# Gating and splitting of the expert weights on GpSimd: whole tensors before, pieces of 512 columns begun step by step after

**Profile.** The page is one execution under the profiler, slowest core; times in us unless marked ns, Lnnn a source line. Parts: engine busy times, 40 slices in busy tenths (PEclk is TensorE's granted clock), DMA queues, the critical chain, the costliest instruction groups (busy, mean ns, idle before and its releaser), DMA issues.

```text
span 302.2 us, 5015 instructions; the slowest of 8 cores (297.3 to 302.2 us)
## 1 busy us (share of the span) xinstructions
PE 272.4 (90%) x1427; PEld 229.5 (76%) x1427; DVE 220.3 (73%) x384; ACT 177.6 (59%) x226; POOL 71.7 (24%) x64
## 2 busy tenths in 40 slices
PE   1397789999999999999999949599999999999986
PEld 1275579998878888888888738378888889997666
DVE  2588965576877778868888898978888654476871
ACT  3476626556665666667566524257567677764671
POOL 5159963570000000000001999600000000000210
PEclk9999979999999999999999988979999999999999
DMA  6940000000000000000075000000000000000000
GB/s 79 301 92 3 0 0 2 0 4 0 0 2 1 0 2 1 0 2 0 0 220 201 0 0 2 0 0 0 2 1 0 4 0 2 0 2 1 0 3 18
DMA packets 3586, 7.16 MB, mean 24 GB/s; under 512 B 588, under 2 KB 1896, under 8 KB 3176
## 3 DMA queue, kind: packets, MB, share of 16 engines
q1 hardware_dynamic: 3560, 6.84, 8.4%
HBM read 6.69 MB, written 0.13 MB: 23 GB/s over the span
## 4 chain that ended last, share of the span: by engine, by line
PE 76%; DVE 9%; issue 8%; ACT 3%; DMA 2%; DVEq 0%; SPq 0%; POOL 0%; ACTq 0%; POOLq 0%
PE psum L1147 10%; PE psum L1282 9%; PE psum L1283 9%; PE psum L1281 9%; PE psum L1323 9%; PE psum L1313 9%; PE psum L1314 9%; DVE p_low L356 3%; DMA x<-x_dram 2%; PE psum L1221 2%; DVE max_parts L812 2%; PE psum L1078 2%; PE psum L1209 1%; PE psum L1066 1%; PE psum L1072 1%
## 5 line engine op out<-in xcount | busy, mean ns | idle before, releaser
L812 DVE TENSOR_REDUCE max_parts<-psum 128x1 f32<-128x512 f32 x128 | 86.8, 689 | 37.0 <-PE psum L1147 34.2
L638 ACT ACTIVATE probs<-psum 128x1024 f32<-128x1024 f32 x63 | 64.7, 1027 | 78.2 <-PE psum L1283 63.7
L356 DVE TENSOR_TENSOR p_low<-probs,p_high 128x1024 fp32r<-128x1024 f32 x58 | 86.5, 1492 | 10.3 <-ACT p_high L643 9.5
L643 ACT CAST p_high<-probs 128x1024 fp32r<-128x1024 f32 x63 | 66.1, 1050 | 8.8
L1281 PE MATMUL psum<-q_high,zt_high 128*128 128x512 f32 (+1 forms) x160 | 60.2, 377 | 0.0
L1282 PE MATMUL psum<-q_low,zt_high 128*128 128x512 f32 (+1 forms) x160 | 56.3, 352 | 0.0
L1283 PE MATMUL psum<-q_high,zt_low 128*128 128x512 f32 (+1 forms) x160 | 56.2, 352 | 0.0
L1147 PE MATMUL psum<-zt_high,q_high 128*128 128x512 f32 x128 | 52.1, 411 | 3.8 <-DVE max_parts L812 3.5
L1313 PE MATMUL psum<-p_high,zv_high 128*128 128x512 f32 (+1 forms) x160 | 54.6, 353 | 0.0
L1314 PE MATMUL psum<-p_high,zv_low 128*128 128x512 f32 (+1 forms) x160 | 54.4, 352 | 0.0
L1323 PE MATMUL psum<-p_low,zv_high 128*128 128x512 f32 (+1 forms) x160 | 41.3, 356 | 3.5 <-DVE p_low L356 3.5
(11 more groups left out here) (148 smaller groups left out, 289.0 us busy)
## 6 DMA issues: line engine op xcount, KB each, us to landing
w<-w_dram SPq DMA_DIRECT2D x3, 1024.0 KB, 11.6
x<-x_dram SPq DMA_DIRECT2D x4, 256.0 KB, 7.5
wk<-wk_dram SPq DMA_DIRECT2D x2, 256.0 KB, 7.9
wq_t<-wq_t_dram SPq DMA_DIRECT2D x2, 256.0 KB, 8.3
wv<-wv_dram SPq DMA_DIRECT2D x1, 512.0 KB, 9.8
wout_pairs<-wout_dram SPq DMA_DIRECT2D x2, 256.0 KB, 9.1
wmod<-wmod_dram SPq DMA_DIRECT2D x1, 256.0 KB, 7.5
wmod<-wmod_dram SPq DMA_DIRECT2D x1, 128.0 KB, 3.0
```

Source lines behind the costliest of these rows:

```text
L356: engine.tensor_tensor(p_low[:, s % SLOTS, :], probs[:, s % 2, :], p_high[:, s % SLOTS, :].bitcast(F32), ALU.subtract).then_inc(low_ok[by], 1)
L638: act.activation(probs[:, s % 2, :], psum[:, SCORE + 2 * (s % 2):SCORE + 2 * (s % 2) + 2, :] .rearrange("p a n -> p (a n)"), ACT.Exp, scal ...
L643: act.copy(p_high[:, s % SLOTS, :], probs[:, s % 2, :]).then_inc(high_ok, 1)
L812: dve.tensor_reduce(max_parts[:, g % 2, n:n + 1], aux_bank(work), AX_X, ALU.max).then_inc(aux_taken, 1)
```

**Timings so far.**

| What | Value |
|---|---|
| Time, median of 3 runs | 303.19 us |
| Span of the profiled execution, slowest core (core 0) | 302.2 us |
| Spans of the other cores | 297.3 to 301.5 us |
| Busy on core 0: PE, DVE, ACT, POOL | 272.4, 220.3, 177.6, 71.7 us |
| Chain that ended last: PE, DVE | 76%, 9% of the span |
| POOL on the expert weights, core 0 | from 165.46 to 194.27 us, 7 instructions |
| Each of the three CASTs to a rounded part, 128x2048 | 2.70 or 2.71 us |
| The four output products (L1221) at 168.74 us together | 0.61 us |
| PE matmul records from 164 to 202 us, core by core | 121, 131, 132, 131, 131, 132, 121, 126 |
| Granted PE clock from 164 to 202 us, core by core | 0.91, 0.96, 0.96, 0.91, 0.96, 1.00, 0.87, 0.87 |
| Granted PE clock from 202 to 262 us, core 0 | 1.00 |

**Reference program.**

```python
h = _layernorm(x, axis=-1) * (1 + ca) + sa
x = x + ga * _L0_attn_ref(h, L0_attn_W_qkv, L0_attn_W_out)
h = _layernorm(x, axis=-1) * (1 + cb) + sb
x = x + gb * _L0_ffn_ref(h, L0_ffn_Wg, L0_ffn_W1, L0_ffn_W2, L0_ffn_W3)
...
h = jnp.einsum('nc,ech->enh', xf, W1)
g = jnp.einsum('nc,ech->enh', xf, W2)
y = jnp.einsum('enh,ehc->enc', jax.nn.silu(h) * g, W3)
out = jnp.einsum('enc,ne->nc', y, combine)
```

**Modification.** W3 is scaled in four pieces of 512 columns. Each piece is begun once `p_low` of one loop step is made: steps 40 to 43. The three splits are done in four pieces each; the CAST of a piece follows the piece before it without a wait, and its subtraction is begun once `p_low` of its step is made: steps 44 to 55, one piece a step. TensorE waits for the same weights as before, by the new count. The work, the sums and the buffers stay the same.

```diff
+PIECES = E * HID // BANK
+GATE_FROM, SPLIT_FROM = 40, 40 + PIECES
...
-            pool.tensor_tensor(w3[:, :, :], w3[:, :, :], gate_rows[:, P:2 * P].rearrange("p (o n) -> p o n", o=1)
-                               .to_broadcast([P, E * HH, P]), ALU.mult).then_inc(w3_ok, 1)
-            pool.wait_ge(w3_ok, 1)
-            pool.tensor_copy(w3_high[:, :, :], w3[:, :, :]).then_inc(w_high_ok, 1)
-            pool.wait_ge(w_high_ok, 1)
-            pool.tensor_tensor(w3_low[:, :, :], w3[:, :, :], w3_high[:, :, :].bitcast(F32), ALU.subtract).then_inc(w_split, 1)
-            for n, (high, low, w) in enumerate(((w1_high, w1_low, w1), (w2_high, w2_low, w2))):
-                pool.wait_ge(w_split, n + 1)
-                pool.tensor_copy(high[:, :], w[:, :]).then_inc(w_high_ok, 1)
-                pool.wait_ge(w_high_ok, n + 2)
-                pool.tensor_tensor(low[:, :], w[:, :], high[:, :].bitcast(F32), ALU.subtract).then_inc(w_split, 1)
-            pool.wait_ge(w_split, 3)
+            per_piece = BANK // P
+            for i in range(PIECES):
+                w = w3[:, per_piece * i:per_piece * (i + 1), :]
+
+                wait_low(pool, GATE_FROM + i)
+                pool.tensor_tensor(w, w, gate_rows[:, P:2 * P].rearrange("p (o n) -> p o n", o=1)
+                                   .to_broadcast([P, per_piece, P]), ALU.mult).then_inc(w3_ok, 1)
+            pool.wait_ge(w3_ok, PIECES)
+            flat = [a[:, :, :].rearrange("p b n -> p (b n)") for a in (w3_high, w3_low, w3)]
+            for n, (high, low, w) in enumerate((flat, (w1_high, w1_low, w1), (w2_high, w2_low, w2))):
+                for i in range(PIECES):
+                    cols = slice(BANK * i, BANK * (i + 1))
+                    piece = PIECES * n + i
+                    pool.tensor_copy(high[:, cols], w[:, cols]).then_inc(w_high_ok, 1)
+                    pool.wait_ge(w_high_ok, piece + 1)
+
+                    wait_low(pool, SPLIT_FROM + piece)
+                    pool.tensor_tensor(low[:, cols], w[:, cols], high[:, cols].bitcast(F32), ALU.subtract).then_inc(w_split, 1)
+            pool.wait_ge(w_split, 3 * PIECES)
```

More of the change, by code:

```diff
@@ L1367, in hidden_units @@
                 if n == 0:
-                    pe.wait_ge(w_split, 3)
+                    pe.wait_ge(w_split, 3 * PIECES)
                 if units_before(n) is not None:
```

**Estimate beforehand.** The prediction took the loop to be bound by TensorE at full clock, with VectorE close behind. For core 0 it summed 303.2 - 12.3 + 1.1 = 292.0 us, range 290.0 to 295.5.

**Effect.** Faster: a run takes 3.9% less time than it did.

| | before | after |
|---|---|---|
| Time, median (us) | 303.36 (303.09 to 304.28) | 291.68 (291.56 to 291.75) |
| Ratio after / before | | 0.9608, 95% interval 0.9592 to 0.9625 |
| Span of the profiled execution, slowest core | 302.2 (core 0) | 290.2 (core 3) |
| Spans of all cores | 297.3 to 302.2 | 287.7 to 290.2 |
| PE busy, share of the span | 272.4, 90% | 268.3, 92% |

The kernel became 3.9% faster, 11.7 us. The runs of before in this table were made beside those of after. The runs of the experiments were made beside seven others of before, and their ratios refer to six of these (301.90 to 303.65 us); the seventh, 312.37 us, is left out because two of its cores ran in a slower state, with a granted clock of 0.92.

A forecast was written before the change was run, and what follows sets the result against it.

The forecast's parts named there:

- About 12.3 us are lost on the slowest core: Eight loop steps beside GpSimd's expert-weight work, core 0: 38.47 us pass where 26.2 were expected, so about 12.3 are lost.
- the two that finish outputs: Two output steps among the eight loop steps: estimated to add 0.4 us each to eight steps of 3.17 us.
- A late `p_low` makes TensorE wait: Expert-weight stretch: `p_low` waits for GpSimd, ScalarE and TensorE wait behind it, 3.49 us ahead of one pair; the clock falls.
- The other cores lose about 2 us less: Cores other than core 0, by matmul records: about 2 us less lost, ends up to 5 us earlier, all near 290.
- A piece of 512 columns takes 1.25 us and its cast 0.68: GpSimd's pieces between two `p_low`: together 1.93 us against a gap of 1.95, fitting just about.
- Up to 1 us is left over: Last three pieces, where the maxima have ended: steps are shorter, up to 1 us allowed in all; the sum adds 1.1.
- Nobody waits for the last piece: Last piece, at step 55: ends some 20 us before the loop does, so no wait for it.
- The strongest way to slower: Pieces slip against steps, each of 16 holding a `p_low`, 1.4 us net: 22 us against 12.3 won, 313 us; slower 0.02.

**Why the prediction was right.**

The main cause: VectorE's `p_low`, a subtraction with both inputs in SBUF, doesn't run beside GpSimd's gating, casts and subtractions. Whichever comes second waits for the end of the other's instruction. With whole tensors of 2048 columns that was up to 4.1 us for one `p_low` (5.30 us where 1.22 is usual), and TensorE, which waits for `p_low` and for the maxima that VectorE makes behind it, stood still for up to 4.08 us at a time. With GpSimd's work on the weights left out (TensorE multiplied other tiles of the same shapes instead), the time fell from 303.3 to 291.6 us; the change, which keeps all of the work, measures 291.7. In the loop, from the start of `p_low` of step 33 to that of step 62, called the loop's stretch here, both take 91.73 us on all but one core of the first, which has 91.72, against 101.0 to 103.8 before. So the change removes the whole loss in the loop.

The page "SBUF — State Buffer" of the Trainium skill, section "Who interferes with whom", says that a VectorE instruction with two SBUF inputs contends with a GpSimd instruction that reads SBUF, that the port pair which the two share is an exclusive lock, and that the order of issue decides who waits. This case's traces agree: `p_low` ended 1.07 or 1.08 us after the end of the GpSimd operation it had met, and a GpSimd cast that came second lasted 1.6 us instead of 0.61. The same section says that an instruction of VectorE with at most one SBUF input doesn't contend, outside the modes that use two ports. The trace agrees for the maxima, which read PSUM: begun beside GpSimd's work before, from 165 to 195 us on core 0, they have a mean of 687 ns, and in the kernel without that work 690.

Point by point:

- *About 12.3 us are lost on the slowest core: 38.47 us for eight steps that should take 26.2.* Measured 103.70 - 91.73 = 11.97 us on that core. The eight steps take 26.50 us after the change and without GpSimd's work alike; the two that finish outputs had been given 0.3 us too little in sum.
- *A late `p_low` makes TensorE wait, 3.49 us ahead of one pair of products, and the clock falls.* Both are in the trace. The longest wait on that core, 4.08 us, was for the maxima behind a late `p_low`, which the forecast didn't name.
- *The other cores lose about 2 us less and all come out near 290.* This came from counts of matmul records and held: six of them lost 9.3 to 10.7, one 12.1; the spans came out at 287.7 to 290.2.
- *A piece of 512 columns takes 1.25 us and its cast 0.68, together just inside the gap of 1.95 us between two `p_low`.* Measured 1.28 to 1.31 and 0.61 where neither waited. The cast's size was taken as a quarter of 2.70 us, which was no free cast: each of those three had stood about 1.0 us behind a `p_low`. The two slips nearly cancel, by luck, and the cast ran over into the next `p_low` by little, as forecast: most `p_low` beside the pieces last 1.22 to 1.5 us. The last two pieces waited for a `p_low` themselves and took 2.12 and 2.04 us.
- *Up to 1 us is left over, for the last pieces above all.* The long ones did come there, 1.95 to 2.29 us in steps 52 to 54, and cost nothing: the loop's stretch is the same as without GpSimd's work. This term of the sum, 1.1 us, should have been nothing. With it and the loss put right the sum is 303.2 - 12.0 = 291.2 us, and 291.68 was measured. So the forecast of 292.0 lies 0.3 us off in part by luck; the 0.5 us between 291.2 and the measured time is not traced to a cause, and the runs of the kernel before that the ratios rest on spread by more (301.9 to 304.3 us).
- *Nobody waits for the last piece.* It ends at 240.63 us, 16 us before the last full-size `p_low` of the loop.
- *The strongest way to slower, with each of 16 pieces holding a `p_low` for some 1.4 us net.* No run came near it. With the pieces let run without any wait, so that they met `p_low` at whatever point they did, all `p_low` together lasted 4.1 to 6.4 us longer than undisturbed ones, and the loop lost 0.2 to 1.2 us, 292.4 us in all. A run in which each of the 16 pieces meets a `p_low` of its own wasn't made.

What the prediction didn't separate is which half of the change carries the gain. Cutting alone gave 292.4 us. Timing alone, with whole tensors begun after `p_low` four steps apart, gave 296.9. So the length of the piece is the cause, and the begun-after-`p_low` part adds about 0.5 us (median over the cores) to a kernel that has the cut. Of the 4.4 us that timing alone won in the loop (101.36 less 96.97), it stays open how much is due to the spacing and how much to the later place; no run held one of them fixed.

The loss before has a second part beside the waits, the clock. Core 5 had the full clock, 2.4 GHz, from 164 to 202 us and lost 9.3 us, 7.8 of them in TensorE's waits for VectorE. Core 0 was granted 0.88, 0.94 and 0.83 in the three windows of ten us from 172 to 202, a mix of 1.2 and 2.4 GHz, and lost 12.0, with about the same waits: 4.1 + 3.5 + 0.4 = 8.0 us. On core 0, 12 of the products of 512 columns that are recorded singly in that stretch took about 0.6 us in place of 0.4 and started about 0.2 us further apart, which makes an estimated 2.4 us. On core 5 none did; on core 6, which lost most (12.1 us), it was 19, or 3.8 us. The waits and this estimate together leave 1.2 to 1.6 us of the loss on each of the eight cores. So the lower clock cost an estimated 0 to 3.8 us, by core, and the waits 5.7 to 8.0. No run held the clock fixed, and it stays open what the remaining 1.2 to 1.6 us are.

**What to carry to other kernels.**

Where GpSimd and VectorE both work from SBUF, look at the longest GpSimd instruction and compare it with the gap between two of VectorE's two-input operations: 4.5 us against 1.95 cost 9 to 12 us here (5.2 with the begins placed and spaced), 2.4 cost 1.0, and 1.3 cost 0.2 to 1.2 when left to run freely and nothing when begun behind the two-input operation. Cut first, as that alone took 303.3 to 292.4 us; placing each piece right behind the operation it must not hold is worth the last half microsecond. An operation stretched from 1.22 to 2.3 us isn't a loss by itself: read whether the engine that bounds the kernel waits, and compare with a run in which the suspected work is left out.

**What the runs showed of the hardware that wasn't expected.**

- A queue of GpSimd instructions, one right behind the other, doesn't keep VectorE out beyond the one it meets. In the kernel with free-running pieces a `p_low` that waited went ahead of the cast next in GpSimd's queue, which then lasted 1.62 us in place of 0.61. The two engines took turns, and no `p_low` on any core lasted over 2.33 us.
- The wait is in the record of the instruction that waits, not in the idle time before it: `p_low` shows as 3.92 us "busy" with no idle time, and a cast of 512 columns as 1.61 us. A duration read beside a busy neighbour is no price; the 2.70 us of the cast of 2048 columns held about 1.0 us of such waiting.
- The same excess (what the `p_low` of the loop's stretch last over 1.22 us each, summed) can cost half as much. Four late `p_low` groups spaced four steps apart (12.2 us in sum, whole tensors begun behind `p_low`) lost 5.2 us, and those of before, close behind each other (12.0), lost 9.6 (medians of the cores). In the first TensorE's longest wait for VectorE is 0.7 us (core 2), in the second it is 3.5 on core 1, which lost 9.6, and 4.1 on core 0. Of the kernel before, core 5 has the largest excess, 13.4 us, and the smallest loss, 9.3.
- A pause of TensorE was followed by a lower clock on some cores and not on others. After its wait of 4.08 us core 0 made products of 512 columns in 0.63 us in place of 0.40; after a wait of 3.52 us on core 5 they took 0.39 as before. What decides it, these traces don't show.
